# Second attention of a four-stage model: heads of a pair on separate halves of TensorE's rows, and DVE's work placed anew

## Chip, cores and metric

One core of one Trainium2 chip. The metric is the device time of one execution in microseconds; lower is better. Engines are named as in the profile: PE is TensorE (matmuls; PEld are its weight loads), DVE is VectorE, ACT is ScalarE, POOL is GpSimd, SP is SyncE, which issues most DMAs.

## What is computed

Input is 32 sequences of 512 tokens with 256 channels. Four residual blocks follow each other, each on the layer-normalised stream: a bucketed local attention with its MLP, a mixture of 8 experts (top 2, a capacity limit), a full attention with a linear position bias, and the experts again. The change is in the full attention:

```python
Q = (x @ Wq + bq).reshape(B, S, H, Hd)      # H = 16 heads, Hd = 16, S = 512
K = (x @ Wk + bk).reshape(B, S, H, Hd)
V = (x @ Wv + bv).reshape(B, S, H, Hd)
scores = einsum('bqhd,bkhd->bhqk', Q, K) * Hd ** -0.5 + bias[h] * (k - q)
out = einsum('bhqk,bkhd->bqhd', softmax(scores), V).reshape(B, S, D)
return out @ Wo + bo
```

## The kernel before

`program` runs four phases one after the other: `phase_local`, `phase_experts`, `phase_alibi` (the second attention, from line 1237) and `phase_experts`.

**Periods and units.** `phase_alibi` is a software pipeline over the 32 sequences. One call of `period(i, ...)` on each engine does the stages F (layer norm, transposes, q and k projections, of sequence i+2), S (values and score maxima, i+1), A (scores, exponentials, products, i), O (normalise, output projection, residual, second layer norm, router logits, i-1) and C (routing, i-2). A period has 32 units `u`, and each engine walks them in order; the whole order of work is written out by hand, with semaphores between the engines.

**The unit on PE.** A unit first issues two score matmuls (line 1657, one for each head of a pair, keys as stationary operand); in odd units after the first, `products` follows (line 1584: four heads, each into its own 32 columns of PE; each is an fp32 matmul and stands as two instructions, so a call is 8); then the maximum matmuls of the next sequence that `max_jobs(u)` gives (line 1670, queries as stationary operand; mostly 2, sometimes 1 or 3; 64 in a period), and last the one job that `MISC` names for this unit: transposes (`n`, `tT`, `nT`, `mT`, `zT`; four 128-column matmuls each), `v` and `y` (8 instructions with 256 columns), `qk` (4 with 512), `cum`, `logit` (16 with 8). There are 22 jobs: in units 2 to 20, and in 26, 27 and 29.

**The stacks.** Scores need more precision than one fp32r pass, so q and k are cut in high and low parts: a head's operand is three blocks of 16 rows (hi·hi, hi·lo, lo·hi). KS holds both heads of a pair, 48 rows each, in one 128-row tile, with position rows behind them (`ROWS = STACK + 6`, that is 102); QS holds each of the 16 heads with its own 48 rows filled and the other head's 48 rows zero. So each matmul contracts over 102 or 103 rows. SP fills the stacks with 24 DMAs a period (`stack_half`), by way of DRAM, and sends the maxima as one row (`m_row`, one DMA for each half).

**Who empties PSUM.** Score banks 0 and 1: ACT, exponential (line 1444). Maximum banks 2, 3 and 4: DVE, a negated maximum (line 1506). Bank 5: the products, copied by ACT (line 1432). Banks 6 and 7 alternate over the `MISC` jobs: ACT copies transposes (1428) and writes the high parts of q and k (1465); DVE subtracts for the low parts in the same unit (1516), adds the value bias (1523), scales the outputs (1540, 1542), and adds the residual (1549). DVE also does both layer norms' statistics (138, 142; unit 1 and unit 20), the second normalisation (152; unit 23) and the routing (units 2, 5, 6, 7, 29, 30). POOL does the first normalisation (152), adds the output bias (1410) and issues the scatter of rows (281).

```python
for s in range(2):
    k = JA.bank(("st", 2 * u + s))
    pe.wait_ge(free[k], JA.turn(i, ("st", 2 * u + s)))
    M.matmul(bank[k][:], KS[p][0:ROWS + 1, 2 * g + e, kt * P:(kt + 1) * P],
             QS[p][0:ROWS + 1, HG * g + 2 * e + s, :], start=True, stop=True).then_inc(full[k], 1)
```

Of the kernel before, what the change touches and what calls it, by code (L numbers as in the profile page):

```python
# [22 lines left out]
F32 = mybir.dt.float32  # L23
# [7 lines left out]
P = 128  # L31
# [103 lines left out]
def statistics(nc, chain, src, st, mv, ready):  # L135

    for t in range(TT):
        ins = nc.vector.bn_stats(st[:, t, :], src[:, t, :])
    chain.link(ins)
# [67 lines left out]
def route_weights(nc, dve, link, b, S, i):  # L207
# [3 lines left out]
    dve.wait_ge(S["gap_exp"], i + 1)  # L211
    link(V.tensor_scalar(pm[:], b["e2"][:], 1.0, None, ALU.add))
    link(V.reciprocal(p[:, 0, :], pm[:]))
    link(V.tensor_tensor(p[:, 1, :], p[:, 0, :], b["e2"][:], ALU.mult))
    link(V.tensor_scalar(pm[:], p[:, 1, :], 0.0, None, ALU.is_gt))
    link(V.tensor_tensor(o[:, 1, :, :], o[:, 1, :, :], over_experts(pm[:]), ALU.mult))
    V.tensor_tensor(b["oh"][:].rearrange("p (t e) -> p t e", e=NE), o[:, 0, :, :], o[:, 1, :, :],
                    ALU.add).then_inc(S["picks_ready"], 1)

def route_ranks(nc, dve, link, b, w, J, bank, full, free, n, S, z, part=None):
# [16 lines left out]
    if part in (None, 2):  # L238
# [138 lines left out]
def phase_local(nc, ctx, used, a, d):  # L377
# [299 lines left out]
    def _(dve):  # L677
# [36 lines left out]
        def period(i, p, on_now):  # L714
            n = i + 2
            for u in range(STEPS + FT + 1):
# [72 lines left out]
                if "C" in on_now:  # L789
# [16 lines left out]
                    if AT["cum"] <= u < AT["cum"] + 3:  # L806
                        route_ranks(nc, dve, chain_c.link, b, w, JM, bank, full, free, n, S, z, u - AT["cum"])
# [429 lines left out]
def phase_alibi(nc, ctx, used, a, d, out):  # L1237
# [9 lines left out]
    ROWS = STACK + 6  # L1247
# [530 lines left out]
```

## Time and profile before

| | |
|---|---|
| median of 3 runs | 6518.86 us (6518.49 to 6529.21) |
| profiled execution | 6541.32 us, of which the span is 6539.5 us |
| mean granted clock of PE | 0.953 of full speed |
| busy in the span | PE 93%, PEld 59%, DVE 58%, ACT 42%, POOL 25% |
| second attention | from about 3386 us to 6090 us |
| longest DVE group | line 1506, 2048 maxima, 1295.2 us |
| longest ACT group | line 1444, 2048 exponentials, 1109.6 us |

A busy time of PE counts each matmul from its start to its modelled end, and matmuls overlap in the pipeline; so the time that a matmul takes from PE is the distance of the starts in a run of equal ones, not its duration. In the timeline, a group of n equal instructions is one line with the start of the first and the length to the end of the last. Waits name who waited and who released it; a wait of a matmul shows up at its weight load (PEld).

### The profile page before, as it was taken

The page shows a single profiled execution, that of the slowest core. Times are in us where ns is not written, and L with a number is a line of the kernel's source. Part 1 is how long each engine was busy: PE and PEld are TensorE (multiplying, and loading weights), DVE is VectorE, ACT ScalarE, POOL GpSimd, SP SyncE. Part 2 cuts the span into 40 slices and gives each one's busy share as a digit, 9 for nine tenths or more (in the row PEclk, how much of TensorE's full clock was granted, in tenths as well). Part 3 has the DMA queues.
Part 4 walks back from the last instruction along what each step waited for, and adds up shares of the span by engine and source line. Part 5 has one row for each costly group of instructions (what it writes and reads, how often), then busy time and mean ns, then how long its engine had stood idle before and what let it go on. Part 6 is the DMA issues. An engine that isn't in the chain of part 4 may idle for free. (4 is left out here: it accounts for less than half of the span.)

```text
span 6539.5 us, 116089 instructions
## 1 busy us (share of the span) xinstructions
PE 6049.3 (93%) x34560; PEld 3886.2 (59%) x34560; DVE 3825.4 (58%) x12571; ACT 2778.2 (42%) x5345; POOL 1645.6 (25%) x1492
## 2 busy tenths in 40 slices
PE   4899999999999999987978999999999999999699
PEld 2566666666666666657964555555555555554598
DVE  4555555555555555534546777777777777775354
ACT  1333344433333344323323555555555555555233
POOL 1122222222222222223541122222222222221355
PEclk7999999999999999998988999999999999999799
DMA  8554445544444455305655545455544444442255
GB/s 204 109 103 105 103 105 111 111 100 102 95 93 87 90 98 98 66 23 128 150 116 96 96 98 98 98 98 99 97 97 92 86 85 85 85 85 49 66 108 89
DMA packets 480244, 638.35 MB, mean 98 GB/s; under 512 B 59694, under 2 KB 301764, under 8 KB 479655
## 3 DMA queue, kind: packets, MB, share of 16 engines
q1 hardware_dynamic: 418048, 562.49, 42.4%
q0 software_dynamic: 61632, 68.47, 6.1%
q8 instruction: 339, 5.55, 0.4%
q14 instruction: 225, 1.84, 0.1%
HBM read 342.27 MB, written 320.34 MB: 101 GB/s over the span
## 5 line engine op out<-in xcount | busy, mean ns | idle before, releaser
L1506 DVE TENSOR_REDUCE b_nm<-b_bank 128x1 f32<-128x512 f32 x2048 | 1295.2, 682 | 471.5 <-PE b_bank L1670 447.8
L1444 ACT ACTIVATE b_pr<-b_bank 128x512 f32<-128x512 f32 x2048 | 1109.6, 595 | 722.7 <-PE b_bank L1657 709.3
L727 DVE CUSTOM_DVE_ANT_0 l_bank<-l_bank,l_mask_q 128x192 f32<-128x192 f32 x2048 | 680.4, 384 | 808.0 <-PE l_bank L862 735.6
L1657 PE MATMUL b_bank<-b_QS,b_KS 103*128 103x512 f32 x2048 | 861.1, 486 | 28.2 <-issue 16.3
L1670 PE MATMUL b_bank<-b_KS,b_QS 102*128 102x512 f32 x2048 | 775.7, 451 | 75.9 <-DVE b_nm L1506 50.1
L635 ACT ACTIVATE l_pr<-l_bank 128x384 f32<-128x384 f32 (+2 forms) x1280 | 531.7, 425 | 634.6 <-PE l_bank L837 625.0
L1670 PEld LDWEIGHTS b_bank<-b_KS,b_QS 102*128 102x128 f32 x2048 | 368.5, 195 | 669.7 <-issue 453.4
L1584 PE MATMUL b_bank<-b_pr,b_VP 128*32 128x512 f32 x4096 | 581.2, 641 | 0.2 <-ACT b_oT L1432 0.2
L1657 PEld LDWEIGHTS b_bank<-b_QS,b_KS 103*128 103x128 f32 x2048 | 379.7, 197 | 255.2 <-ACT b_pr L1444 139.6
L837 PE MATMUL l_bank<-l_QS,l_KS 97*128 97x384 f32 (+2 forms) x1280 | 524.8, 417 | 0.0
L939 PE MATMUL l_bank<-l_nT,l_w 128*128 128x512 f32 x1024 | 493.4, 604 | 28.5 <-ACT l_mT L623 21.9
L872 PE MATMUL l_bank<-l_w,l_parts 128*128 128x256 f32 x2048 | 478.6, 379 | 0.0
L872 PEld LDWEIGHTS l_bank<-l_w,l_parts 128*128 128x128 f32 x2048 | 389.1, 190 | 148.5 <-issue 107.1
L623 ACT ACTIVATE l_parts<-l_bank,l_bf 128x512 f32<-128x512 f32 x256 | 175.9, 687 | 701.8 <-PE l_bank L939 701.8
L862 PE MATMUL l_bank<-l_KS,l_QS 96*128 96x192 f32 x2048 | 424.1, 309 | 46.2 <-DVE l_nm L727 24.2
L835 PE MATMUL l_bank<-l_mask_k,l_identb 128*128 128x384 bf16 (+2 forms) x1280 | 389.3, 304 | 57.8 <-ACT l_pr L635 21.2
L862 PEld LDWEIGHTS l_bank<-l_KS,l_QS 96*128 96x128 f32 x2048 | 322.9, 196 | 146.7 <-issue 80.8
L1229 PE MATMUL e__bank<-e_w2p,e_h 128*128 128x256 f32 x3072 | 384.4, 285 | 0.7 <-DVE e_h L1171 0.7
L1215 PE MATMUL e__bank<-e_xT,e_w1p 128*128 128x512 f32 x1536 | 365.3, 394 | 11.7 <-DVE e_xT L1160 11.7
L1229 PEld LDWEIGHTS e__bank<-e_w2p,e_h 128*128 128x128 f32 x3072 | 372.7, 192 | 1.3 <-DVE e_h L1171 1.1
L281 POOL DMA_INDIRECT d_queue<-b_z,b_idx x256 | 253.0, 988 | 459.2 <-DVE b_idx L245 375.7
L1215 PEld LDWEIGHTS e__bank<-e_xT,e_w1p 128*128 128x128 f32 x1536 | 287.7, 190 | 70.0 <-issue 12.5
(229 smaller groups left out, 8814.3 us busy)
## 6 DMA issues: line engine op xcount, KB each, us to landing
l_QS<-d_q_parts SPq DMA_DIRECT2D x384, 128.0 KB, 7.2
l_KS<-d_k_parts SPq DMA_DIRECT2D x384, 128.0 KB, 7.7
b_QS<-d_q_parts SPq DMA_DIRECT2D x384, 128.0 KB, 6.8
b_KS<-d_k_parts SPq DMA_DIRECT2D x384, 128.0 KB, 7.3
e_x<-d_queue SPq DMA_DIRECT2D x64, 520.0 KB, 4.5
d_q_parts<-l_parts SPq DMA_DIRECT2D x64, 512.0 KB, 2.7
d_k_parts<-l_parts SPq DMA_DIRECT2D x64, 512.0 KB, 2.7
d_q_parts<-b_parts SPq DMA_DIRECT2D x64, 512.0 KB, 2.7
```

What stands on the lines that cost most here:

```text
L635: A.activation(pr[0:nk, slot % 2, 2 * e:2 * e + 2, 0:nq], bank[e][0:nk, 0:2 * nq].rearrange("p (h q) -> p h q", h=2), ACT.Exp).then_inc(fr ...
L727: ins = V.tensor_tensor_reduce(of_head, of_head, mask_q[:], 1.0, -3e38, ALU.add, ALU.max, nm[:, t, 2 * hp + e:2 * hp + e + 1])
L837: M.matmul(to, KS[p][0:STACK + 1, hp, kt * P:kt * P + nk], QS[p][0:STACK + 1, 2 * hp:2 * hp + 2, q0:q1], start=False, stop=True).then_inc( ...
L862: ins = M.matmul(bank[at][:, e * QW:(e + 1) * QW], QS[p][0:STACK, 2 * hp + e, t * P:(t + 1) * P], KS[p][0:STACK, hp, t * P:t * P + QW], st ...
L872: ins = M.matmul(bank[5 + q][:, t % 2 * C:(t % 2 + 1) * C], G[m % 4][:, t * P:(t + 1) * P], w2[:, m, :], start=m == 0 and t % 2 == 0, stop ...
L1215: ins = M.matmul(bank[k][:], w1[at][:, wp, c, m * P:(m + 1) * P], xT[:, xp, c, :], start=(c, wp, xp) == parts[0], stop=(c, wp, xp) == part ...
L1229: ins = M.matmul(bank[k][:, t % 2 * C:(t % 2 + 1) * C], h[:, hp, m, t * P:(t + 1) * P], w2[at][:, wp, m, :], start=(m, hp, wp) == parts[0] ...
L1444: A.activation(pr[:, slot % 2, 2 * (u % 2) + s, :], bank[k][:], ACT.Exp).then_inc(free[k], 1)
L1506: V.tensor_reduce(nm[:, t, h:h + 1], bank[at][:], AX.X, ALU.max, negate=True).then_inc(free[at], 1)
L1584: ins = M.matmul(outputs[32 * s:32 * s + 32, :], VP[p][:, kt, HG * g + s, :], pr[:, slot % 2, s, :], start=kt == 0, stop=kt == TT - 1)
L1657: M.matmul(bank[k][:], KS[p][0:ROWS + 1, 2 * g + e, kt * P:(kt + 1) * P], QS[p][0:ROWS + 1, HG * g + 2 * e + s, :], start=True, stop=True) ...
L1670: M.matmul(bank[at][:], QS[1 - p][0:ROWS, h, t * P:(t + 1) * P], KS[1 - p][0:ROWS, h // 2, :], start=True, stop=True).then_inc(full[at], 1)
```

## The change

The parts, all in `phase_alibi` (the first attention calls the cut-up routing helpers with the same steps in the same order):

- **Stacks.** The even head of a pair lies in rows 0 to 52, the odd one in rows 64 to 116, in QS and KS alike; QS loses its zero rows and has 8 columns of heads instead of 16. Matmuls contract over 52 or 53 rows, of the one or the other half. `stack_pairs` still issues 24 DMAs of the same size a period, `m_row` two where it was one. The two large memsets on DVE and on POOL at the start go.
- **Order on PE.** Score of head 0 (rows 0 to 52), a maximum of the odd head (rows 64 to 116), score of head 1 (rows 64 to 116), the maximum of the even head (rows 0 to 52); then products; then the `MISC` job. Maxima come in twos: 0, 2 or 4 in a unit (none in 0, 4 and 29; four in 14, 21 and 28). `zT` moves from units 26 and 27 to 27 and 28.
- **Value bias.** Added to the output bias by way of `wo` once at the start (two matmuls and an add); the value banks are now copied by ACT.
- **DVE.** The low parts of q and k and the residual adds move one unit later, behind that unit's maxima; statistics are halved over units 0, 1 and 18, 21; the routing steps are spread (2 and 3; 5 to 8; 29 to 31).
- **POOL.** Does the second normalisation, behind the statistics.

```diff
-    for s in range(2):
-        k = JA.bank(("st", 2 * u + s))
-        pe.wait_ge(free[k], JA.turn(i, ("st", 2 * u + s)))
-        M.matmul(bank[k][:], KS[p][0:ROWS + 1, 2 * g + e, kt * P:(kt + 1) * P],
-                 QS[p][0:ROWS + 1, HG * g + 2 * e + s, :], start=True, stop=True).then_inc(full[k], 1)
+    todo_max = [(k, 1 - s) for k in max_jobs(u) for s in range(2)] if "S" in on_now else []
+    if "A" in on_now:
+        score(i, p, u, 0)
+    for k, e in todo_max[:1]:
+        maximum(i + 1, 1 - p, k, e)
+    if "A" in on_now:
+        score(i, p, u, 1)
+    for k, e in todo_max[1:]:
+        maximum(i + 1, 1 - p, k, e)
     if u % 2 == 1:
         if u > 1 and "A" in on_now:
             products(i, p, u // 2 - 1)
...
+def score(i, p, u, s):
+    hp, kt, k = 2 * (u // 8) + u % 2, u % 8 // 2, JA.bank(("st", 2 * u + s))
+    pe.wait_ge(free[k], JA.turn(i, ("st", 2 * u + s)))
+    M.matmul(bank[k][:], of_parity(KS[p], s, ROWS + 1)[:, hp, kt * P:(kt + 1) * P], of_parity(QS[p], s, ROWS + 1)[:, hp, :],
+             start=True, stop=True).then_inc(full[k], 1)
+
+def maximum(i, p, k, e):
+    hp, t, at = k // TT, k % TT, JS.bank(("s", 2 * k + e))
+    if k % 16 == 0 and e == 1:
+        pe.wait_ge(stacked[k // 16], 16 * HALF_DMAS * (i + 1))
+    pe.wait_ge(free[at], JS.turn(i, ("s", 2 * k + e)))
+    M.matmul(bank[at][:], of_parity(QS[p], e, ROWS)[:, hp, t * P:(t + 1) * P], of_parity(KS[p], e, ROWS)[:, hp, :],
+             start=True, stop=True).then_inc(full[at], 1)
...
-    ROWS = STACK + 6
+    FIRST = (0, P // 2)
+    BIAS, ROWS = 3 * HD, 3 * HD + 4
...
-    JS = Turns([(("s", n), 2 + n % 3) for n in range(2 * UNITS)])
+    JS = Turns([(("s", 2 * k + 1 - s), 2 + (2 * k + s) % 3) for k in range(NPAIR * TT) for s in range(2)])
...
+def of_parity(stack, e, rows):
+    return stack[FIRST[e]:FIRST[e] + rows]
...
+def stack_pairs(sp, QS, KS, half, bounce, sem):
+    by_head = {k: v.rearrange("s (f a e d) n -> s f e d a n", f=2, e=2, d=HD) for k, v in bounce.items()}
+    for blk, (q, k) in enumerate(((0, 0), (0, 1), (1, 0))):
+        for e in range(2):
+            to = P // 2 * e + HD * blk
+            for dst, name, part in ((QS, "q", q), (KS, "k", k)):
+                sp.dma_start(dst[to:to + HD, 4 * half:4 * half + 4, :].bitcast(F32), by_head[name][part, half, e]).then_inc(sem, 16)
...
 # m_row
+        for e in range(2):
+            at = FIRST[e] + ROWS
+            sp.dma_start(QS[buf][at:at + 1, 4 * f:4 * f + 4, :].bitcast(F32), mT[f][4 * e:4 * e + 4, :].bitcast(F32)).then_inc(m_in[f], 16)
...
 # POOL, end of a period
+                pool.wait_ge(S["rstdO"], i)
+                apart(pool, S["pool_passed"])
+                normalize_on(V, res, z[:, :, 0:C], mv["O"], rs["O"][:, 0, :]).then_inc(S["z_ready"], 1)
...
 # ACT
+                for q in range(2):
+                    if u == AT["v", q] and "S" in on_now:
+                        at = JM.bank(("v", q))
+                        after(act, S["pv_done"], NG * TT * i)
+                        act.wait_ge(full[at], JM.turn(n, ("v", q)))
+                        A.activation(VP[1 - p][:, 2 * q:2 * q + 2, :, 0:HD],
+                                     bank[at][:].rearrange("p (t h d) -> p t h d", t=2, d=HD), ACT.Copy).then_inc(free[at], 1)
...
 # DVE, start
-        V.memset(QS[0][:].bitcast(F32), 0.0)
-        V.memset(KS[0][:].bitcast(F32), 0.0)
...
+        V.tensor_copy(bv_all[:], bv[:].unsqueeze(2).broadcast_to([P, CT, P])).then_inc(S["bv_ready"], 1)
+        dve.wait_ge(S["bv_folded"], 1)
+        V.tensor_tensor(bo[:], bank[6][:, 0:C], bo[:], ALU.add).then_inc(S["consts"], 1)
...
 # DVE, units
-                        if u == AT["qk", m]:
+                        if u == AT["qk", m] + 1:
...
-                        if u == AT["y", q]:
+                        if u == AT["y", q] + 1:
...
-                    if u == 20:
-                        statistics(nc, chain_o, res, st["O"], mv["O"], S["statsO"])
-                    if u == 23:
-                        dve.wait_ge(S["rstdO"], i)
-                        normalize(nc, res, z[:, :, 0:C], mv["O"], rs["O"][:, 0, :]).then_inc(S["z_ready"], 1)
+                    if u == 18:
+                        statistics(nc, chain_o, res, st["O"], mv["O"], S["statsO"], (0, 1))
+                    if u == 21:
+                        statistics(nc, chain_o, res, st["O"], mv["O"], S["statsO"], (2, 3))
```

## Rows read from the trace of the kernel before

**Rows 1.** The page: busy time of the whole program (share of the span), instructions.
```profile
PE 6049.3 (93%) x34560; PEld 3886.2 (59%) x34560; DVE 3825.4 (58%) x12571; ACT 2778.2 (42%) x5345; POOL 1645.6 (25%) x1492
```

**Rows 2.** Source view of line 1410, once a period: count, ns, first and last start.
```profile
L1410 POOL TENSOR_TENSOR b_res<-b_res,b_bo x27: 2378/2391/2400, 3692.6 to 5801.6; 128x1024 f32<-128x1024 f32 x27
```

**Rows 3.** Windows view: 2300 us of the second attention.
```profile
core 0: us, PE busy (x) PEld busy (x) DVE busy (x) ACT busy (x) POOL busy (x), PEclk, DMA share, GB/s
...
3500.00:5800.00 2300.00, 2211.58 (x10770) 1187.35 (x10773) 1643.32 (x3829) 1218.43 (x2295) 489.21 (x470) 0.96 0.50 93
```

**Rows 4.** Timeline of PE, units 14 to 17: start us, length us, group, count.
```profile
4508.29 0.86 PE L1670 MATMUL b_bank<-b_KS,b_QS 102*128 102x512 f32 x3
4508.99 0.60 PE L160 MATMUL b_bank<-b_ident,b_on 128*128 128x128 f32 x4
...
4510.23 1.07 PE L1584 MATMUL b_bank<-b_pr,b_VP 128*32 128x512 f32 x8
4511.23 0.74 PE L1670 MATMUL b_bank<-b_KS,b_QS 102*128 102x512 f32 x2
4511.80 1.88 PE L1619 MATMUL b_bank<-b_tT,b_wqk 128*128 128x512 f32 x4
...
4514.45 1.89 PE L1633 MATMUL b_bank<-b_wo,b_nT 128*128 128x256 f32 x8
4515.99 0.82 PE L1657 MATMUL b_bank<-b_QS,b_KS 103*128 103x512 f32 x2
4516.74 0.64 PE L1584 MATMUL b_bank<-b_pr,b_VP 128*32 128x512 f32 x4
```

**Rows 5.** Timeline of PE in the first attention.
```profile
1008.87 0.47 PE L862 MATMUL l_bank<-l_KS,l_QS 96*128 96x192 f32 x2
1009.18 0.60 PE L160 MATMUL l_bank<-l_ident,l_z 128*128 128x128 f32 x4
1009.71 0.24 PE L835 MATMUL l_bank<-l_mask_k,l_identb 64*64 64x128 bf16 x1
...
1009.99 1.93 PE L912 MATMUL l_bank<-l_hT,l_wqkv 128*128 128x512 f32 x4
1011.85 0.24 PE L835 MATMUL l_bank<-l_mask_k,l_identb 64*64 64x128 bf16 x1
```

**Rows 6.** Timeline of PE, unit 29 of a period.
```profile
4547.14 1.85 PE L266 MATMUL b_bank<-b_wr,b_nT 128*128 128x8 f32 x16
```

**Rows 7.** Windows view: two drops of PE's clock.
```profile
4551.20:4554.50 3.30, 3.30 (x12) 1.10 (x4) 2.61 (x9) 1.02 (x3) 0.00 (x0) 0.50 0.04 14
4629.60:4639.80 10.20, 9.24 (x27) 3.43 (x28) 4.33 (x12) 3.96 (x8) 0.00 (x0) 0.50 0.08 24
```

**Rows 8.** Waits view, 3700 to 5800 us (26 periods): total us, times, longest us.
```profile
DVE b_parts L1516 <- ACT b_parts L1465: 144.5, 103, 1.5
...
PEld b_bank L1670 <- DVE b_nm L1506: 113.9, 221, 1.6
PEld b_bank L1657 <- ACT b_pr L1444: 95.3, 321, 0.7
```

**Rows 9.** Groups view, same stretch: count, busy us, mean ns, idle before.
```profile
L1506 DVE TENSOR_REDUCE b_nm<-b_bank 128x1 f32<-128x512 f32 x1657 | 1049.2, 682 | 369.9 <-PE b_bank L1670 346.9 <-issue 15.9 <-DVE b_o L198 1.2
L1444 ACT ACTIVATE b_pr<-b_bank 128x512 f32<-128x512 f32 x1659 | 898.8, 594 | 575.5 <-PE b_bank L1657 564.9
...
L152 POOL TENSOR_SCALAR b_t<-b_x,b_mvF,b_rsF 128x256 f32<-128x256 f32 x104 | 126.7, 1223 | 5.6 <-POOL b_rsF L290 5.6
```

**Rows 10.** Timeline of DVE, units 20 to 23.
```profile
4531.13 0.38 DVE L142 BATCH_NORM_AGGREGATE b_mvO<-b_stO 128x2 f32<-128x6 f32 x4 [0.15 <-DVE b_stO L138]
...
4536.38 1.37 DVE L152 TENSOR_SCALAR b_z<-b_res,b_mvO,b_rsO 128x256 f32<-128x256 f32 x4
```

**Rows 11.** Timeline of DVE at the start of the second attention.
```profile
3388.08 6.88 DVE L1481 MEMSET b_QS<- 128x8192 f32 x1 [14.69 <-issue]
3395.77 3.47 DVE L1482 MEMSET b_KS<- 128x4096 f32 x1 [0.80 <-issue]
```

More of the change, by code:

```diff
@@ L132, in stack, with statistics @@
             sp.dma_start(KS[to:to + HD, :, kcol:kcol + T].bitcast(F32), by_head[k]).then_inc(S["stacked"], 16)
-def statistics(nc, chain, src, st, mv, ready):
-    for t in range(TT):
+def statistics(nc, chain, src, st, mv, ready, tiles=range(TT)):
+    for t in tiles:
         ins = nc.vector.bn_stats(st[:, t, :], src[:, t, :])
+    if t < TT - 1:
+        return
     chain.link(ins)
@@ L806, in period @@
                     if AT["cum"] <= u < AT["cum"] + 3:
-                        route_ranks(nc, dve, chain_c.link, b, w, JM, bank, full, free, n, S, z, u - AT["cum"])
+                        for part in ((0,), (1,), (2, 3))[u - AT["cum"]]:
+                            route_ranks(nc, dve, chain_c.link, b, w, JM, bank, full, free, n, S, z, part)
             if isinstance(i, int) and i == 1:
@@ L1259, in max_jobs @@
     def max_jobs(u):
-        first, last, jobs = 8, 3, NH * TT
+        first, last, jobs = 8, 3, NPAIR * TT
         rest = UNITS - first - last
@@ L1266, in before, with column @@
             busy = min(v, first) + max(0, v - (UNITS - last))
-            return 3 * busy // 2 + (jobs - 3 * (first + last) // 2) * min(max(0, v - first), rest) // rest
-        done = (before(u), before(u + 1))
-        return range(*done)
+            return 3 * busy // 4 + (jobs - 3 * (first + last) // 4) * min(max(0, v - first), rest) // rest
+        return range(before(u), before(u + 1))
+    def column(hp, e):
+        return 8 * (hp // 4) + 4 * e + hp % 4
+    def of_parity(stack, e, rows):
+        return stack[FIRST[e]:FIRST[e] + rows]
     def sb(name, shape, dt=F32):
@@ L1291, in phase_alibi @@
     parts = [sb(f"parts{n}", [P, 2, T], F32R) for n in range(2)]
-    QS, KS = ([sb(f"{n}{p}", [P, heads, T], F32R) for p in range(2)] for n, heads in (("QS", NH), ("KS", NPAIR)))
+    QS, KS = ([sb(f"{n}{p}", [P, NPAIR, T], F32R) for p in range(2)] for n in ("QS", "KS"))
     VP = [sb(f"VP{p}", [P, TT, NH, 2 * HD]) for p in range(2)]
@@ L1517, in period @@
                                                    ALU.add, ALU.subtract).then_inc(free[at], 1)
-                for q in range(2):
-                    if u == AT["v", q] and "S" in on_now:
-                        after(dve, S["pv_done"], NG * TT * i)
-                        dve.wait_ge(full[JM.bank(("v", q))], JM.turn(n, ("v", q)))
-                        at = JM.bank(("v", q))
-                        V.tensor_tensor(VP[1 - p][:, 2 * q:2 * q + 2, :, 0:HD], bank[at][:].rearrange("p (t h d) -> p t h d", t=2, d=HD),
-                                        bv[:].rearrange("p (h d) -> p h d", d=HD).unsqueeze(1).broadcast_to([P, 2, NH, HD]),
-                                        ALU.add).then_inc(free[at], 1)
                 if "C" in on_now:
@@ L1569, in _ @@
         M = nc.tensor
+        pe.wait_ge(S["weights"], LOADED)
+        pe.wait_ge(S["bv_ready"], 1)
+        for c in range(CT):
+            ins = M.matmul(bank[6][:, 0:C], bv_all[:, c, :], wo[:, c, :], start=c == 0, stop=c == CT - 1)
+        ins.then_inc(S["bv_folded"], 1)
+        pe.wait_ge(S["consts"], 1)
         open_banks(pe, free)
-        pe.wait_ge(S["weights"], LOADED)
-        pe.wait_ge(S["consts"], 1)
         def products(i, p, slot):
```

115 lines of the change are left out of this document (55 added, 60 removed), and 2 rows, old and new, of the table MISC.

## The prediction

> **What bounds the kernel now.** I read the page first: PE is busy for 93% of the span, far ahead of DVE [rows 1]. Only the second attention changes, so I took one stretch of it, where PE is at 96% and DVE at 71% [rows 3], and the length of a period from an instruction that runs once in each: (5801.6 - 3692.6) / 26 = 81.1 us [rows 2]. PE's busy time counts the pipeline twice, so I went to the timeline for the distance of starts. Three maxima take 0.70 us from start to start of what follows, 0.233 each; a fp32 instruction with 512 columns takes (1.88 - 0.6) / 3 = 0.43, one with 256 columns 0.216, a 128-column transpose 0.11 [rows 4], and one of 8 columns still 0.11, which I read as the pitch of weight loads [rows 6]. A period on PE alone:
>
> - 128 scores and maxima, 0.233 each: 29.8
> - 16 calls of products, two rounds of 0.43: 13.8
> - qk 16 x 0.43 = 6.9; v and y 32 x 0.216 = 6.9; transposes 48 x 0.11 = 5.3; logit 1.8; cum some 0.4: 21.3
> - going into and out of the products' column mode: behind the eight y instructions (they end 8 x 0.216 after 4514.45) and two scores, the products should start at 4516.64 and start at 4516.74, 0.10 late; products of 4510.23 and two maxima should end at 4511.56 and end at 4511.80, 0.24 late [rows 4]. 16 x 0.34 = 5.4
>
> Together 70.3 us. The granted clock of 0.96 [rows 3] costs another 3.2, and 7.6 are left for waits. The waits view agrees: PE's weight loads waited (113.9 + 95.3) / 26 = 8.0 us a period, for DVE's maxima and for ACT's exponentials about equally [rows 8]. So PE sets the pace, and DVE and ACT brake it in single units, because there are only three maximum banks and two score banks.
>
> **The change part by part.**
>
> *Pairs on two halves of the rows.* The columns of the products show that four matmuls on separate parts of the array start almost at once: four of some 0.62 us each end within 0.64 [rows 4]. No row shows this for row halves. The bounds: nothing gained, if they run one behind the other; and a unit of four in two pitches, 0.47 instead of 0.93 us, 0.46 x 32 = 14.8 us a period. I take a value near the good end, since the products are the nearest row, but add the weight loads: each matmul has its own load of 128 columns, at a pitch of 0.11 [rows 6], so the partner starts 0.11 later; and the order is even, odd, odd, even, so the third, on the rows of the second, starts at about 0.34 and the unit's four are through at 0.57. That saves 0.36 x 32 = 11.5 us.
>
> The Trainium skill ("TensorE: Matmul & The Clock Gate", Part 3) says that matmuls on separate row groups start about 4 ns apart and that a weight load overlaps a running matmul where the row group differs; by it the saving would be the upper bound. The trace agrees for column groups only.
>
> *Mode switches.* Before, PE changes its tiling 32 times a period. Now the pairs have one of their own: 16 entries into products, 27 into pairs (behind 16 odd units and 11 even ones with a job) and 22 into a job, 65 in all. Into products I keep 0.10. For the 49 others the low bound is 0.09: four transposes should take 0.44, and a matmul with a 64-row tile follows after 0.53 [rows 5]. The high bound is the 0.24 behind products, again with a load of 128 columns. Between them, leaving a 512-column run for a 64-row tile: 1.86 - 4 x 0.43 = 0.14 [rows 5]. I take 0.18, for the wide weights: 1.6 + 8.8 - 5.4 = +5.0 us (0.6 to 8.0). [...]
>
> PE's own time becomes 70.3 - 11.5 + 5.0 = 63.8, 6.5 less.
>
> *DVE.* Two value adds of the size of a maximum (0.68 [rows 9]) and the normalisation (1.4 [rows 10]) leave: 2.8 of 57.9 us (1643.3 / 2300 x 81.1 [rows 3]), to 55. The low parts, one unit later, end DVE's idling for ACT's high parts, 144.5 / 26 = 5.6 us [rows 8]; it lies in units 13 to 19, where PE's qk and y jobs are longer than DVE's work, so I give it nothing. Their banks come free one unit later, one unit before the next job on them: nothing, while DVE is not behind.
>
> *ACT.* Gains two copies of the size of an exponential (0.6): 43 + 1.2 us. Nothing, as they stand behind the exponentials of units 2 and 3, while PE is on the long v jobs. Without that cover 1.2.
>
> *POOL.* Gains 4 x 1.22 = 4.9 us [rows 9] behind the statistics. Before, DVE's aggregates end at 4531.51 and the normalisation starts at 4536.38, being held for unit 23 [rows 10]. Now POOL needs the root (some 1.3) and 4.9, 6.2 in all, and PE asks for z behind unit 27's products, by my pace some 7 to 7.5 us on. The margin is about 1 us. Nothing is queued behind it on POOL until the next period; if it is late, PE waits, 1 to 2 us a period.
>
> *SP.* `m_row` issues two DMAs for one: two more issues a period, under 1 us on SP, beside everything. The stacks keep their 24 DMAs and bytes.
>
> *Start.* Memsets of 6.88 and 3.47 us leave DVE [rows 11], and a small bias chain through PE comes. The gain lies between 0 and 10.4; I take 2, since loads and the new chain then end last.
>
> *What is given back.* A unit cannot be shorter than its two exponentials, 898.8 / 1659 = 0.54 each [rows 9]: units 0, 22, 24, 26 and 30 have no job and no products, so their saving is lost. Units 5 to 8 hold 8 maxima of 0.63 (1049.2 / 1657 [rows 9]), 5.1 us, beside the scaling and all the rank arithmetic; 20, 21 hold 6 and the statistics; 31 to 1 and 28, 29 are close to the search for the two best. There DVE ends last, and PE's saving turns into waits for maximum banks. I count ten such units. With 17 of 32 left, 6.5 x 17 / 32 = 3.5 us a period, 77.6 instead of 81.1. Times 30 full periods, 103 us; the period with maxima alone, at the start, is DVE's already. With the start, 105 us: 6541.3 to 6436 in the profiled execution, which is 22.5 above the median; from the median 6518.9, **6414 us**.
>
> **The rivals.**
>
> *A, a much larger gain.* Partners start together, and switches cost 0.09. PE's own time falls by 14.8 - 0.6 = 14.2, to 56, level with DVE's 55. For it: products start together. Against it: 64-row tiles with wide weights were never seen here. By the same share, 7.5 a period: 6292 us. Chance 0.22. (The page's rule of 4 ns, above, leads to this case.)
>
> *B, no difference.* DVE and POOL take all of it: maxima come in twos, fours in units 14, 21 and 28, on three banks, and z is late by 1 to 2 us. For it: DVE's order decides many units already. Against: half of PE's waits is ACT's, and units 9 to 19 have DVE to spare. 6505 to 6532 us. Chance 0.14.
>
> *C, slower: pairs run one behind the other.* The place is line 1657's and 1670's successors. If the partner starts a full 0.233 later, the switches are left, +5.0 a period; with 17 to 32 of the units paying, +80 to +150, so 6600 to 6670 us. It decides from a saving of less than 5.0 / 64 = 0.08 us a pair, a partner more than 0.15 behind. For it: no row shows row halves together. Against: column parts do. Chance 0.13. If neither overlap nor switches appeared, the case would be B.
>
 With shorter work and more idling in units 20 to 31, a second drop of 10.2 us in each period would cost 5.1 us, 153 in all: 6414 + 153 = 6567 us. Against: units 20 to 22 wait already without one. Chance 0.13.
>
> **How the numbers follow.** My forecast, with 6360 to 6490 around it (switches at 0.6 to 8.0, z late), has 0.38. The range goes from 6280, half of A, to 6590, all of D; beyond lie the rest of A (0.08) and C (0.12). A measurement of this kernel tells 0.2%, 13 us, from no change. Faster: A, forecast and a part of B, 0.65; within: 0.10; slower: C, D and the rest of B, 0.25.
>
> **What would show it.** In the changed timeline, a score and the maximum behind it with starts 0.11 apart (0.01 is A, 0.23 is C); two maxima behind products no more, but a job 0.1 to 0.24 late; a period of 77 to 78 us by line 1410's successor; weight loads that wait for DVE in units 6 to 9 and 21 to 24; DVE's wait for ACT's high parts gone; z ready less than 1.5 us ahead of its transposes; one drop of the clock a period. I am wrong if PE's wait for maxima exceeds 8 us a period, or the mean clock falls below 0.94.

## The result: 0.27% faster, not 1.6%

Over 20 runs each, the changed kernel took 6515.8 us (6494.2 to 6530.1) and the kernel before 6530.8; the ratio is 0.9973 [0.9963, 0.9984]. The forecast was 105 us off the time; some 18 came. The profiled execution of the changed kernel has a span of 6500.2 us, 39.3 less than before, at a mean granted clock of 0.933 (before 0.953).

The page after, busy time of the whole program, to [rows 1]:

```profile
PE 5881.0 (90%) x34564; PEld 3569.5 (55%) x34564; DVE 3737.7 (58%) x12379; ACT 2808.1 (43%) x5409; POOL 1791.3 (28%) x1622
```

The windows view of the second attention after, columns as in [rows 3]:

```profile
3500.00:5700.00 2200.00, 2015.08 (x10480) 882.89 (x10480) 1539.20 (x3565) 1212.58 (x2286) 599.87 (x559) 0.91 0.51 95
```

The source view of the instruction that runs once a period, to [rows 2]:

```profile
L1436 POOL TENSOR_TENSOR b_res<-b_res,b_bo x28: 2370/2390/2422, 3700.4 to 5840.7; 128x1024 f32<-128x1024 f32 x28
```

A period is (5840.7 - 3700.4) / 27 = 79.3 us, 1.8 less than before, where 3.5 were forecast. PE is busy for 92% of the stretch instead of 96%, and its clock is 0.91 instead of 0.96: PE works less and is granted less.

Where did 39.3 us come from? First to last score of the second attention: 2490.2 us instead of 2550.9, so -60.7 (forecast -103). From the end of the first experts to the first score: 153.0 us instead of 136.0, so +17.0 (forecast -2). The rest is +4.4.

**The pair.** The timeline of PE after, one unit of four with products and a job, to [rows 4]:

```profile
4501.57 0.50 PE L1683 MATMUL b_bank<-b_QS,b_KS 53*128 53x512 f32 x1
4501.57 0.49 PE L1692 MATMUL b_bank<-b_KS,b_QS 52*128 52x512 f32 x1
4501.91 0.39 PE L1683 MATMUL b_bank<-b_QS,b_KS 53*128 53x512 f32 x1
4501.91 0.40 PE L1692 MATMUL b_bank<-b_KS,b_QS 52*128 52x512 f32 x1
4502.24 1.06 PE L1619 MATMUL b_bank<-b_pr,b_VP 128*32 128x512 f32 x8
4503.23 1.98 PE L1654 MATMUL b_bank<-b_tT,b_wqk 128*128 128x512 f32 x4
4505.15 0.50 PE L1683 MATMUL b_bank<-b_QS,b_KS 53*128 53x512 f32 x1
```

A score and the maximum behind it start together (3 to 4 ns apart in the records), not 0.11 apart, and the second pair starts 0.34 us behind the first. Four scores and maxima cost 0.67 us up to the products instead of 0.93 and a switch. The qk job should take 4 x 0.43 = 1.72 and the next unit starts 1.92 behind it: 0.20 for a switch (forecast 0.18).

**The clock.** The windows view after, over one period and the two drops ahead of it:

```profile
core 0: us, PE busy (x) PEld busy (x) DVE busy (x) ACT busy (x) POOL busy (x), PEclk, DMA share, GB/s
4433.60:4440.40 6.80, 6.54 (x28) 1.85 (x20) 4.77 (x12) 2.19 (x4) 3.87 (x5) 0.50 0.77 149
4454.10:4464.30 10.20, 8.27 (x31) 2.50 (x29) 6.89 (x24) 4.75 (x10) 0.00 (x0) 0.50 0.10 33
4481.40:4484.80 3.40, 3.40 (x16) 1.22 (x8) 1.92 (x9) 0.64 (x2) 1.41 (x2) 0.50 0.04 13
4484.80:4532.60 47.80, 44.93 (x242) 19.98 (x240) 33.81 (x62) 28.13 (x53) 15.00 (x14) 1.00 0.49 109
4532.60:4546.20 13.60, 12.67 (x44) 5.30 (x40) 9.35 (x31) 6.22 (x12) 4.10 (x5) 0.50 0.43 88
```

Before, [rows 7] show one drop at the end of a period. Now there are two or three: in units 21 to 24 (4433.6), at the end of the period (4454.1 and 4532.6) and in units 9 and 10 (4481.4). Summed from the records of the granted clock, PE stands 14.0 us a period at 1.2 GHz, and stood 6.8 before. Of the 14.0, 9.9 lie in units 30 to 2, 2.1 in units 9 and 10 and 2.0 in units 21 to 24; the 6.8 all lay in units 30 to 2.

**The waits.** The waits view after, 3700 to 5700 us (25 periods), to [rows 8]:

```profile
DVE b_nm L1544 <- PE b_bank L1692: 444.9, 345, 3.1
...
PEld b_bank L1683 <- ACT b_pr L1473: 224.9, 478, 1.2
...
PEld b_bank L1692 <- DVE b_nm L1544: 116.7, 143, 1.5
```

PE's loads wait for ACT 9.0 us a period (3.7 before), for DVE 4.7 (4.4 before); DVE's wait for ACT's high parts is gone, as foretold. One more row has grown, from 16.3 to 30.4 us in 12 times (same view and stretch, before and after):

```profile
PE b_bank L1657 <- issue: 16.3, 12, 2.5
```

```profile
PE b_bank L1683 <- issue: 30.4, 12, 3.8
```

It is PE itself, which stands still ahead of the first score of every second period and waits for nothing that the profile shows. `periods` loops over bodies of two periods, and the stops lie where PE turns back to the start of its loop, 12 times in the program. Unit 31, which holds them, takes 4.7 us there before and 5.5 after, and 2.25 and 2.0 elsewhere at full clock. Spread over all periods of the 24 that the next section counts, that is 1.1 and 1.6 us a period. Why PE stops there, and longer in the changed kernel, is open.

The DVE waits lie in few units. Unit 9, PE and then DVE:

```profile
4479.32 0.40 PE L1683 MATMUL b_bank<-b_QS,b_KS 53*128 53x512 f32 x1
4480.74 0.50 PE L1692 MATMUL b_bank<-b_KS,b_QS 52*128 52x512 f32 x1 [1.02 <-DVE b_nm L1544]
4481.16 1.79 PE L1619 MATMUL b_bank<-b_pr,b_VP 128*32 128x512 f32 x8
```

```profile
4479.37 0.26 DVE L1573 RECIPROCAL b_sums<-b_bank 128x16 f32<-128x16 f32 x1
4479.66 0.42 DVE L1575 TENSOR_TENSOR b_on<-b_bank,b_sums 128x256 f32<-128x256 f32 x1
4480.00 1.28 DVE L1544 TENSOR_REDUCE b_nm<-b_bank 128x1 f32<-128x512 f32 x2
```

DVE comes to unit 8's maxima only at 4480.00, behind the scaling and the ranks of units 5 to 8; PE idles 1.02 us for a bank, and the clock drops at 4481.4, right behind.

**The start.** The timeline of DVE after, to [rows 11], and the DMA issues view after, 3380 to 3412 us (KB each, median us to landing):

```profile
3385.46 1.76 DVE L1517 MEMSET b_VP<- 128x2048 f32 x1 [13.51 <-PEq L1744]
...
3409.48 0.17 DVE L1524 COPY b_z<-b_ids 128x4 f32<-128x4 f32 x1 [21.76 <-DMA b_wr<-in_router]
```

```profile
b_x<-d_x SPq DMA_DIRECT2D x1, 512.0 KB, 18.7
...
b_wr<-in_router SPq DMA_DIRECT2D x1, 8.0 KB, 18.3
```

The memsets went, and DVE idles 21.8 us instead, for loads of SP that land 18 us after their issue; in the kernel before the same two took 4.6 and 3.8 us.

### The profile page after: what moved, and what is told of

The parts are those of the page before. It is cut to its first block and busy times, and to the rows that moved or that the text cites. A ratio compares the mean times of both kernels' runs of the same rounds, so it can differ in the third digit from the quotient of the medians.

```text
span 6500.2 us, 116260 instructions
## 1 busy us (share of the span) xinstructions
PE 5881.0 (90%) x34564; PEld 3569.5 (55%) x34564; DVE 3737.7 (58%) x12379; ACT 2808.1 (43%) x5409; POOL 1791.3 (28%) x1622
## 5 line engine op out<-in xcount | busy, mean ns | idle before, releaser
L1683 PE MATMUL b_bank<-b_QS,b_KS 53*128 53x512 f32 x2048 | 861.1, 503 | 137.2 <-ACT b_pr L1473 99.1
L1692 PE MATMUL b_bank<-b_KS,b_QS 52*128 52x512 f32 x2048 | 880.8, 497 | 95.9 <-DVE b_nm L1544 74.4
L1683 PEld LDWEIGHTS b_bank<-b_QS,b_KS 53*128 53x128 f32 x2048 | 342.7, 200 | 704.7 <-issue 373.4
L1619 PE MATMUL b_bank<-b_pr,b_VP 128*32 128x512 f32 x4096 | 623.1, 684 | 0.4
L1692 PEld LDWEIGHTS b_bank<-b_KS,b_QS 52*128 52x128 f32 x2048 | 360.1, 198 | 188.5 <-DVE b_nm L1544 156.2
```

What stands on the lines that cost most here:

```text
L1619: ins = M.matmul(outputs[32 * s:32 * s + 32, :], VP[p][:, kt, HG * g + s, :], pr[:, slot % 2, s, :], start=kt == 0, stop=kt == TT - 1)
L1683: M.matmul(bank[k][:], of_parity(KS[p], s, ROWS + 1)[:, hp, kt * P:(kt + 1) * P], of_parity(QS[p], s, ROWS + 1)[:, hp, :], start=True, sto ...
L1692: M.matmul(bank[at][:], of_parity(QS[p], e, ROWS)[:, hp, t * P:(t + 1) * P], of_parity(KS[p], e, ROWS)[:, hp, :], start=True, stop=True).t ...
```

## The experiments

The theory formed from the traces: at full clock the halves save about what was forecast, and PE's shorter, more broken activity lets the clock drop more often, which takes it back. The rivals: the halves don't overlap enough; the new places of DVE's and POOL's work cause the waits; the start alone makes the difference. Twelve more kernels ran; e8 is a measurement behind the attention, ran once and is not in the table. "Half clock" is the time per period at 1.2 GHz, from the records of the granted clock between the first scores of units 0 (24 periods); "period" is from the source view of the instruction named above.

| kernel | ratio to before | period | half clock |
|---|---|---|---|
| before | 1 | 81.1 | 6.8 |
| changed | 0.9973 [0.9963, 0.9984] | 79.3 | 14.0 |
| e1_same_half | 1.0487 [1.0450, 1.0525] | 90.4 | 24.9 |
| e2_dve_moves_alone | 0.9902 [0.9877, 0.9928] | 78.9 | 3.6 |
| e3_halves_alone | 1.0336 [1.0312, 1.0361] | 88.0 | 29.3 |
| e4_maxima_by_slack | 0.9841 [0.9817, 0.9866] | 76.3 | 11.3 |
| e5_full_rows_slack | 0.9928 [0.9911, 0.9946] | 78.6 | 6.7 |
| e6_fill_53_rows | 0.9910 [0.9886, 0.9934] | 77.5 | 10.7 |
| e7_fill_128_rows | 0.9825 [0.9804, 0.9846] | 75.8 | 5.3 |
| e9_start_fix | 0.9953 [0.9933, 0.9973] | 79.3 | 14.2 |
| e10_slack_fill_start | 0.9799 [0.9775, 0.9823] | 75.3 | 5.0 |
| e11_fill_in_changed | 0.9956 [0.9938, 0.9974] | 78.2 | 6.7 |
| e12_fill_29 | 0.9835 [0.9811, 0.9859] | 76.7 | 5.7 |

### No overlap: both heads on the same rows

```diff
 # score, line 1683; maximum, line 1692, likewise (e -> 0)
-M.matmul(bank[k][:], of_parity(KS[p], s, ROWS + 1)[...], of_parity(QS[p], s, ROWS + 1)[...],
+M.matmul(bank[k][:], of_parity(KS[p], 0, ROWS + 1)[...], of_parity(QS[p], 0, ROWS + 1)[...],
```

> Odd heads are computed from the even heads' rows (their output is wrong), so both matmuls of a pair stand on rows 0 to 52 and cannot overlap; tile mode, order, banks and every other engine stay as in the changed kernel. Theory W (the overlap is real, but waits and clock give most of it back): starts of a pair go from 0.004 to 0.23 us apart, PE's own time grows by some 14 us a period, waits shrink by about 5 and the granted clock of the stage goes from 0.91 back to 0.94 or more; 6600 to 6720 us. Rival N (the pairs are worth nothing to the time, DVE and ACT set it): within 20 us of the changed kernel, 6515.

The odd heads are computed from the even heads' rows here, so the output is not the model's; everything else stays. The period is 11.1 us longer than the changed kernel's, so the overlap of the pairs is real. Half of 24.9 us at most is the clock's part; at full clock the period would be 78.0 or more, at least 4.4 above the changed kernel's 73.6 (next experiment). At most the other 6.7 are clock. The time, 6856 us, is above the 6720 expected, because the clock of the stage fell to 0.87 where 0.94 or more was expected. The windows view shows PE busy for 98% of the stretch, more than in any other kernel, and yet a clock of 0.87.

```profile
3500.00:5700.00 2200.00, 2154.95 (x9229) 1056.83 (x9227) 1365.00 (x3146) 1088.53 (x2013) 522.40 (x487) 0.87 0.46 86
```

So it isn't idling alone that drops the clock. Here PE had hardly idled, with its scores and maxima on 53 rows, one after the other, and the clock did not stay up.

### The new places of DVE's and POOL's work without the halves

```diff
 # the changed kernel, with the stacks, the constants and m_row of the kernel before
-    BIAS, ROWS = 3 * HD, 3 * HD + 4
+    ROWS = STACK + 6
...
-            M.matmul(bank[k][:], of_parity(KS[p], s, ROWS + 1)[:, hp, kt * P:(kt + 1) * P], of_parity(QS[p], s, ROWS + 1)[:, hp, :],
+            M.matmul(bank[k][:], KS[p][0:ROWS + 1, hp, kt * P:(kt + 1) * P], QS[p][0:ROWS + 1, 2 * hp + s, :],
```

> The changed kernel with the stacks of before: 102 and 103 rows, the zero rows, one DMA for the maxima's row; DVE, ACT and POOL placed as in the changed kernel, PE's order score, maximum, score, maximum. Theory W: PE's own time as before (70), clock at 0.95 to 0.96, placement worth 0 to 1 us a period: 6490 to 6540 us. Rival P (the placement is what gave the 0.27%, the halves gave nothing): the same ratio as the changed kernel, 0.995 to 0.998. Rival Q (the placement costs time and the halves save it): above 6560.

Faster than the changed kernel, by intervals that don't meet. Its windows view:

```profile
3500.00:5700.00 2200.00, 2085.99 (x10559) 1130.42 (x10560) 1540.86 (x3580) 1220.53 (x2310) 606.29 (x565) 0.98 0.52 96
```

A clock of 0.98, and 2.2 us a period less than before, where 0 to 1 were expected. Unit by unit, the medians where the clock stayed full add up to 77.8 us a period before, 76.5 here and 73.6 in the changed kernel. (The last sum is the weakest: units 0, 1, 2 and 31 stood at full clock only twice each there, units 0 to 2 never inside the 24 periods, so 7.9 us of it rest on the ends of the pipeline.) At full clock the places give 1.3 us and the halves 2.9; the halves add 10.5 us at half clock, and they end up 0.4 us longer than this kernel.

### The halves without the new places

```diff
 # the kernel before, with the halves, the pairs and PE's order of the change; DVE, ACT and POOL stay
-    ROWS = STACK + 6
+    FIRST = (0, P // 2)
+    BIAS, ROWS = 3 * HD, 3 * HD + 4
```

> The kernel before with the row halves, PE's new order and maxima in twos; DVE, ACT and POOL keep their places (value bias on DVE, normalisation of unit 23 on DVE, low parts in their own unit, z transposes in 26 and 27). Theory W: DVE is 3 us a period busier and idles for ACT's high parts again, so more of PE's saving is lost: 6530 to 6570 us, clock 0.92 or lower in the stage. Rival M (what counts is that z comes earlier from DVE than from POOL): 6480 to 6505.

The halves alone make the kernel 3.4% slower, 6758 us, far beyond the 6530 to 6570 expected. Its windows and its waits, 3700 to 5700 us:

```profile
3500.00:5700.00 2200.00, 1981.03 (x9495) 846.75 (x9494) 1472.32 (x3374) 1082.61 (x2025) 422.55 (x406) 0.84 0.46 87
```

```profile
DVE b_parts L1540 <- ACT b_parts L1490: 220.4, 92, 2.8
PEld b_bank L1681 <- DVE b_nm L1530: 202.4, 182, 2.5
```

DVE idles for ACT's high parts again, now 220 us in the stretch, is late with the maxima, and the clock stands low for 29 of 88 us. The new places are what makes the halves bearable.

### Maxima where DVE has time

```diff
+    PAIRS = (0, 1, 1, 2, 0, 1, 0, 1, 0, 1, 1, 1, 1, 2, 1, 2, 1, 2, 1, 2, 0, 1, 1, 1, 1, 1, 1, 2, 1, 1, 0, 1)
     def max_jobs(u):
-        return range(before(u), before(u + 1))
+        return range(sum(PAIRS[:u]), sum(PAIRS[:u + 1]))
...
-                for k, e in todo_max[1:]:
+                for k, e in todo_max[1:2]:
                     maximum(i + 1, 1 - p, k, e)
 # behind the products
+                for k, e in todo_max[2:]:
+                    maximum(i + 1, 1 - p, k, e)
```

> The changed kernel with the 32 pairs of maxima placed by DVE's slack: two in the long units 3, 13, 15, 17, 19 and 27 (the second behind the products), none in 0, 4, 6, 8, 20 and 30, one in the others, instead of two in 14, 21 and 28 and one nearly everywhere. Theory W: PE's waits for maximum banks at units 9, 14, 21 and 28 (1.4, 0.6, 1.2, 0.6 us above the units' own time) go, and the drops of the clock at 9 to 10 and 21 to 24, which stand behind two of them, go too: 3 to 6 us a period, 6340 to 6430 us, clock 0.94 in the stage. Rival R (the clock drops because matmuls on half the rows count for less, wherever PE waits or not): half-clock time stays at 14 us a period and the gain is under 2.5 us a period, 6440 to 6500 us.

1.3% faster than the changed kernel. Unit 9 takes 2.58 us instead of 3.77 (at full clock), unit 21 1.99 instead of 3.33, unit 14 1.40 instead of 2.33 and unit 28 1.27 instead of 2.33, 4.5 us in all; units 3, 13, 15, 17, 19, 27 and 29, with a pair more each, give 3.5 of it back, and the rest comes from units 8 and 23 and from the clock. No drop of the clock is left in units 8 to 28; those behind the logit matmuls, in units 30 to 2, all stay (13.6, 10.2 and 13.6 us in three periods). So half of the expectation held: the drops behind the two DVE waits went, but the clock of the stage came to 0.92, not 0.94, and 11.3 us a period at half clock are left.

### The same places of the maxima on full rows

```diff
 # the kernel with maxima where DVE has time, on the stacks of the kernel before (as in the second experiment)
```

> Both undone or moved: full rows (102, 103) as in e2_dve_moves_alone and the maxima placed by slack as in e4_maxima_by_slack. With e2, e4 and the changed kernel it closes a square. Theory R (half rows save 3.0 us a period at full clock and give 3.4 back by the clock, whatever the waits): it is level with e4 or a little faster, 6390 to 6440 us, with 3 to 5 us a period at half clock against e4's 11. Rival W2 (the clock only drops where PE waits, and with the waits gone halves are pure gain): slower than e4 by 2 us a period or more, 6500 us and above.

Here the places are worth nothing: 0.9928 beside 0.9902, with intervals that overlap. At full clock units 9, 14, 21 and 28 shrink by 3.8 us here too (4.5 on halves), units 6, 8 and 23 by 0.7, and the seven with a pair more grow by 3.4 (3.5 on halves). What is left, 1.1 us, goes to the clock: 6.7 us at half clock instead of 3.6. On halves it went down, 14.0 to 11.3. Neither expectation held in full: the time, 6477 us, lies between them. The four kernels make a square. On the changed kernel's places of maxima the halves cost 0.7% (0.9973 beside 0.9902 on full rows), on the new ones they win 0.9% (0.9841 beside 0.9928). The places pay 3.0 us a period on halves and 0.3 on full rows; that this is because waits had brought the clock down on halves fits the drops that went in units 9, 10 and 21 to 24, but it is argued, and it is not the whole: some 2 us of the 3.0 are there at full clock.

### Idle matmuls behind the logits, on 53 rows and on 128

```diff
 # e7, 128 rows: the kernel with maxima where DVE has time; at the ends of units 30, 31, 0 and 1, into bank 6, read by nobody
+            M.matmul(bank[6][:, 0:C], ident[:], wqk[:, 0, 0:C], start=True, stop=True)
 # e6, 53 rows: the same places
+            for _ in range(2):
+                M.matmul(bank[6][:], of_parity(KS[p], 0, ROWS + 1)[:, hp, 0:P], of_parity(QS[p], 0, ROWS + 1)[:, hp, :],
+                         start=True, stop=True)
```

> e4_maxima_by_slack plus two idle matmuls (53 rows, 512 columns, result never read, into a misc bank that is free) at the end of units 30, 31, 0 and 1, where PE otherwise waits for exponentials: some 0.47 us each time, 1.9 us of PE a period. Theory I (idling alone makes the clock drop): half-clock time falls from 11 to under 5 us a period and the time falls by 1 to 3 us a period, 6350 to 6410 us. Rival R (matmuls on half the rows count for less): half-clock time stays above 8 us a period and the time is the same or up to 2 us a period longer, 6430 to 6500 us.

> As e6_fill_53_rows, but the idle matmul is a fp32 one on all 128 rows with 256 columns, 0.43 us each time, with a mode switch of some 0.2 us on either side. Theory I: half-clock time falls as in e6, the switches cost 1 to 2 us a period: 6380 to 6440. Theory R: half-clock time falls clearly further than in e6, although the time filled is the same.

Both fill about the same time of PE. The windows view of the 53-row kernel, and of the 128-row kernel:

```profile
3500.00:5700.00 2200.00, 2095.91 (x10879) 943.96 (x10879) 1590.59 (x3642) 1223.54 (x2329) 607.48 (x568) 0.92 0.51 98
```

```profile
3500.00:5700.00 2200.00, 2085.90 (x11082) 922.28 (x11081) 1617.03 (x3711) 1241.78 (x2368) 622.21 (x580) 0.96 0.52 99
```

PE's busy time is the same within 0.5%. On 53 rows the filling leaves the half clock at 10.7 us a period and costs 0.7% of the time; on 128 rows the half clock is 5.3 us, and the cost is paid back, though the ratios of this kernel and of the one without filling, 0.9825 and 0.9841, can't be told apart. The two fillings differ in number format and in the switch of mode too; the next experiment holds the format equal.

### The clock by the rows in use, measured by itself

```diff
 # the changed kernel, and PE alone behind its second attention, each behind 64 dense 103-row matmuls
+        for pads in (1, 2, 4, 8):
+            for work in ("full", "half", "pair"):
...
+                        run(0, 0, rows_end, T)
+                        if work == "pair":
+                            run(2, 64, 117, T)
+                        for _ in range(pads):
+                            run(0, 0, rows_end, 8)
```

> The changed kernel with a measurement behind the second attention's last unit: twelve stretches of some 40 us on PE alone, each behind 15 us of dense matmuls. A stretch repeats one 512-column matmul on 103 rows, or one on 53 rows, or two side by side on rows 0 to 52 and 64 to 116, and 1, 2, 4 or 8 matmuls of 8 columns. Theory R: at the same number of small ones, the granted clock is lower for 53 rows than for 103, and the pair stands near the 103. Theory I (only the share of time with columns streaming counts): the same clock for all three. It adds some 650 us.

A cycle is one 512-column matmul (for the pair two, side by side) and 1, 2, 4 or 8 matmuls of 8 columns. "Full" is 103 rows (of which 53 to 63 hold zeros), "half" 53 rows. The kernel ran once. The windows view, stretches in the order full, half, pair; first one small matmul per cycle, then two, then four:

```profile
core 0: us, PE busy (x) PEld busy (x) DVE busy (x) ACT busy (x) POOL busy (x), PEclk, DMA share, GB/s
6099.60:6140.30 40.70, 40.70 (x239) 35.40 (x238) 0.00 (x0) 0.00 (x0) 0.00 (x0) 1.00 0.00 0
6155.00:6228.40 73.40, 73.40 (x241) 61.85 (x240) 0.00 (x0) 0.00 (x0) 0.00 (x0) 0.53 0.00 0
6245.90:6287.10 41.20, 41.20 (x361) 35.41 (x361) 0.00 (x0) 0.00 (x0) 0.00 (x0) 1.00 0.00 0
6302.10:6356.70 54.60, 54.60 (x268) 48.88 (x269) 0.00 (x0) 0.00 (x0) 0.00 (x0) 0.72 0.00 0
6373.20:6446.30 73.10, 73.10 (x271) 64.58 (x270) 0.00 (x0) 0.00 (x0) 0.00 (x0) 0.53 0.00 0
6464.00:6535.90 71.90, 71.90 (x362) 63.53 (x361) 0.00 (x0) 0.00 (x0) 0.00 (x0) 0.54 0.00 0
6553.40:6625.00 71.60, 71.60 (x300) 66.23 (x299) 0.00 (x0) 0.00 (x0) 0.00 (x0) 0.53 0.00 0
```

In the first three, PE is busy all the time and issues the same cycles; on 103 rows the clock is 1.00, on 53 rows 0.53, on two halves side by side 1.00, and the half-row stretch takes 73 us instead of 41. By the records of the granted clock, the half-row stretch falls to the lower level 4 us after its start and stays there. With two small matmuls, 103 rows keep the full clock for 24 us and then fall to the lower level for the rest of the stretch (0.72 in all), and the pair falls 6 us after its start (0.54). With four and eight, all six stretches fall. So at the same busy time the rows in use made the difference to the clock, 1.00 or 0.53, and with four or more small matmuls to each large one it fell on any rows. The 16 of the logits are such small matmuls; that they bring it down in the kernel is argued from here.

The Trainium skill ("TensorE: Matmul & The Clock Gate", Part 1) says that the gate follows how busy the engine has been. With busy taken as the profile's busy time, that would give one clock for all of these stretches, as each is 100% busy. They have 1.00 and 0.53; here the measurement decides.

### The start

```diff
 # POOL, ahead of its DMAs for the position rows
+        pool.wait_ge(S["weights"], LOADED)
+        pool.wait_ge(S["x_in"], 16)
```

> The changed kernel, with POOL's eight DMAs of position rows issued only when the stage's weights and first rows have landed. In the changed kernel the large memsets no longer hold POOL back, its DMAs meet SP's loads, and the last load takes 18.3 us to land instead of 3.8. Theory S (this collision is what made the first score of the profiled execution 15.5 us later than before): the loads land within 4 us again and the time falls by 8 to 14 us, ratio to the changed kernel 0.998 to 0.9987. Rival: the start is late because the maxima-only periods run at the low clock; then under 3 us.

Before, POOL's DMAs for the position rows (four there) stood behind its own memsets and went out at 3401.8. Without the large memsets, the changed kernel's eight go out from 3387.7, together with SP's loads. Here they wait, and the router weights land 3.8 us after issue, as before. DVE's timeline of this kernel:

```profile
3396.01 1.76 DVE L1519 MEMSET b_VP<- 128x2048 f32 x1 [13.51 <-PEq L1746]
...
3405.56 0.17 DVE L1526 COPY b_z<-b_ids 128x4 f32<-128x4 f32 x1 [7.29 <-DMA b_wr<-in_router]
```

From the end of the first experts to the first score it is 138.7 us, where the changed kernel has 153.0 and the kernel before 136.0. That is 14.3 us; the ratios, 0.9953 and 0.9973, differ by 13 us, as expected, but their intervals overlap.

The Trainium skill ("DMA: Bandwidth & Descriptors", Issuing engines are not separate DMA queues) says that DMAs of all engines interleave on the same 16 DMA engines. The trace agrees: 18.3 us beside POOL's, 3.8 without them.

### Together, and the filling in two other places

```diff
 # together: maxima where DVE has time, 128-row filling in units 30, 31, 0, 1, the start
 # the changed kernel with filling
+                if u in (22, 24, 26) and on_now == ALL_STAGES:
+                    fill(7, JM.turn(n, ("zT", 0)))
+                if u in (30, 31) and on_now == ALL_STAGES:
+                    fill(6, JM.turn(n + 1, ("v", 0)))
+                if u in (0, 1) and on_now == ALL_STAGES:
+                    fill(6, JM.turn(n, ("v", 0)))
 # together, with one more
+                if u == 29 and on_now == ALL_STAGES:
+                    fill(p, JM.turn(n + 1, ("v", 0)), 7)
```

> Maxima by slack (e4), the idle matmuls on 128 rows (e7) and the start of e9 together, as a version that may beat both kernels. If the parts add: 0.9825 less 0.0015 to 0.002, so 0.9805 to 0.981 of the kernel before, 6400 to 6410 us. If the start is hidden anyway: 0.9825.

> The changed kernel, order and maxima untouched, with the idle 128-row matmuls in units 22, 24, 26, 30, 31, 0 and 1, where PE waits for ACT. They compute nothing that is used; all they can bring is the clock. Theory R (the clock took what the halves gave): half-clock time falls from 14 to 5 to 8 us a period and the time by 1 to 3 us a period, 0.983 to 0.993 of the changed kernel. Rival V (the clock only falls where PE waits, and costs nothing there): the time is the same or longer by the fill, 1.000 to 1.008 of the changed kernel, however the clock moves.

> e10_slack_fill_start with one more idle 128-row matmul right behind the 16 logit matmuls of 8 columns in unit 29, on PE's own path there (0.43 us and up to 0.4 of switching). Theory R: the drop that starts in units 29 and 30 becomes rarer, half-clock time under 3 us a period, which gives back at most 1.3 us a period against 0.4 to 0.8 spent: within 0.2% of e10. If the drop has another start, it is 0.5 to 0.8 us a period slower, 0.3% to 0.4%.

Together: 6398.9 us, 0.9799 [0.9775, 0.9823], the lowest ratio of the study, in an interval that overlaps those of e4, e7 and e12. In the changed kernel the filling halves the time at half clock, 14.0 to 6.7 us, and shortens the period by 1.1 us. By the same medians at full clock, the seven idle matmuls make the period 1.3 us longer (74.9 instead of 73.6), and what stands above this sum falls from 5.9 to 3.4: about 1.9 of it clock, 0.5 the stop at PE's turn. So 7.4 us less at half clock gave back some 2 us, not half of it, and the filling ate most of that. The ratio, 0.9956, can't be told from 0.9973, and 0.983 to 0.993 of the changed kernel, as expected, was not reached. One more idle matmul in unit 29 costs 0.54 us there (4.39 instead of 3.85), and brings nothing back, though it stands right behind the logits (5.7 us at half clock beside 5.0, where under 3 was expected); the period is 1.4 us longer, of which 0.6 is a longer stop at PE's turn.

## Why the prediction was wrong, point by point

- **Overlap.** Right. The partner starts 3 to 4 ns behind and not 0.11 us, which is rival A's mechanism. The Trainium skill ("TensorE: Matmul & The Clock Gate", Part 3) says about 4 ns for row groups, and the trace agrees. But the second pair starts 0.34 us behind the first, just where the prediction has its third matmul, and the products follow at 0.67, the prediction's 0.57 + 0.10. Counted as two pitches of 0.233 for four matmuls, the halves save 0.466 x 32 = 14.9 us a period, not 11.5; the 0.11 more between the pairs then stands among the switches.
- **Switches.** Out of a job 0.20 us where 0.18 was taken. Counted by units, with all that goes beyond the two pitches: one with products and a job loses 0.20 up to the products, 0.13 behind them (0.99 for 0.86) and 0.20 behind the job, 0.53 where it lost 0.34 before; one with a job alone loses 0.20 and 0.19, where it lost nothing. 11 x 0.19 + 11 x 0.39 is 6.4 us, not 5.0. By this count PE's own time fell by 14.9 - 6.4 = 8.5 us a period, not by 6.5.
- **What is given back at full clock.** 77.8 to 73.6 us, 4.2 less; the prediction's 81.1 and 77.6 are 77.9 and 74.4 without their 3.2 for the clock, 3.5 less. Right in mechanism: PE's weight loads now wait 9.0 us a period for ACT's exponentials (3.7 before), and a unit isn't shorter than two of them.
- **The step that failed: "The granted clock of 0.96 costs another 3.2."** It was measured before and carried over to the changed kernel. Above the sums at full clock stand 3.4 us before and 5.9 after (79.4, by the first scores, less 73.6). Of these, 1.1 and 1.6 are PE's stop at the turn of its loop, which the prediction didn't have, and 2.3 and 4.2 are the clock. So of the 4.2 us won the clock takes 1.9, some 60 us in 32 periods, and the stop 0.5. A microsecond at half clock costs some 0.35 (4.2 us for 12.0 outside the units with the stop), not 0.5: unit 0 at half clock takes 1.48 us instead of 1.25, as its two exponentials bound it too. Rival D had this mechanism, over-sized: 7.2 us more a period at the lower level, not 10.2, and 1.9 of cost, not 5.1. D let it come from idling in units 20 to 31 alone. The runs show three places: behind the DVE waits of units 5 to 9 and 21 (gone when the maxima move), and at the end of the period, behind the logits' small matmuls, where the drop has grown from 6.8 to 9.9 us. They also show a cause that the prediction didn't have: with matmuls on one half of the rows the clock fell where it stayed full with ones on both (0.53 beside 1.00). A pair side by side holds it like a full one; that a partner which waits for its bank, as at 4480.74, leaves the other alone in this sense is argued, not shown.
- **The start: "I take 2".** The bounds were 0 and 10.4 us gained; 17.0 were lost. The prediction costed the memsets that leave DVE and not those that leave POOL, which had held back its DMAs for the position rows. This is a mis-sized term of 19 us, and its sign was off too.
- **The places.** Forecast as nothing. They are worth 1.3 us a period at full clock, and 3.2 us less at half clock (6.8 to 3.6), in all 2.2 us; without them the halves lose 3.4%.
- **POOL.** The normalisation in one row of its timeline, and the transposes that read it in PE's:

```profile
4519.26 4.83 POOL L154 TENSOR_SCALAR b_z<-b_res,b_mvO,b_rsO 128x256 f32<-128x256 f32 x4 [0.22 <-POOL b_rsO L296]
```

```profile
4526.00 0.66 PE L162 MATMUL b_bank<-b_ident,b_z 128*128 128x128 f32 x4
```

  z is ready at 4524.09, 1.9 us ahead. Not late, as forecast; the margin is more than the 1 us of the sum and the 1.5 named as a sign.
- **The signs named ahead.** "I am wrong if ... the mean clock falls below 0.94": it fell to 0.933. PE's wait for maxima, 4.7 us a period, stayed below its mark of 8. "One drop of the clock a period": two or three.

The sum for the profiled execution: -4.2 x 32 = -134 at full clock and +2.5 x 32 = +80 for the clock (some 60) and PE's stop are -54 of the -60.7 measured between the first and the last score; with +17.0 for the start and +4.4 for the rest, -39.3. What stays open: how much of the drops behind the logits is the idling of units 30 to 2 and how much the small matmuls; the last experiments show that 128-row filling halves them, and no run took the idling away alone. Open too is what sets PE's stop at the turn of its loop.

## What to carry to other kernels

Carry the clock as a term of its own in each sum: here its old value did not hold once PE's work was shorter and on half the rows. Before matmuls are halved in rows and paired, move other engines' late work out of their way: halves alone lost 3.4%; with DVE's work and the maxima spread the kernel won 1.6%, 0.9% of it by the halves. When work is taken away from an engine that also issues DMAs, ask what its DMAs will now collide with.

## What was not expected of the hardware

- Matmuls on two halves of the rows start 3 to 4 ns apart, each with its own weight load of 128 columns; the next such pair starts 0.34 us later, where equal matmuls on all rows follow at 0.233.
- PE at full busy time, one 512-column matmul on 53 rows and one of 8 columns in turn, is granted 0.53 of its clock; on 103 rows, or with the other half beside it, 1.00.
- Eight software DMAs of POOL made a load of 8 KB land after 18.3 us instead of 3.8.
- Idle work can pay: four matmuls a period that nobody reads took the half clock from 11.3 to 5.3 us a period at no cost in time that could be measured.
- PE stood still at each turn of its loop, 1.4 us on average before and 2.5 after, while the profile names nothing that it waited for.
